# One-block pipeline and resident small vectors in the expert blocks of a graph network with feed-forward layers

## The chip, the core and the metric

The kernel runs on one core of a Trainium2 chip. The metric is the device time of one execution in microseconds (us); the median of three runs of the kernel before is 6280.8 us (6280.06 to 6284.14). One further execution was profiled.

## What is computed

1,875 nodes with 256 features go through four pairs of a graph layer and a feed-forward layer; each result is added to the nodes. Only the four feed-forward layers matter here. They send each token to its experts, and an expert is two matrix products with a function between them:

```python
# first: 936 chosen tokens, one expert, F = 1024
y = einsum('bkh,hd->bkd', gelu(einsum('bkd,dh->bkh', sel, w1) + b1), w2) + b2
# second: one of 8 experts for each token, F = 1024
hmid = relu(einsum('ecd,edf->ecf', buf, w1) + b1); ybuf = einsum('ecf,efd->ecd', hmid, w2) + b2
# third: two of 8 experts, F = 1024, each expert with its own scale and shift in front
xe = xn * ln_g[e] + ln_b[e]; h = gelu(xe @ W1[e] + b1[e]); y = h @ W2[e] + b2[e]
# fourth: two of 16 experts, F = 512
h = relu(x @ w1[e] + b1[e]); expert_out = h @ w2[e] + b2[e]
```

All of it is float32, and so are the weights in memory: for F = 1024 each of an expert's two matrices is 1 MB, for F = 512 it is 512 KB.

## The kernel before

A token's row is scattered to a slot in memory such that each block of 128 slots belongs to one expert (`scatter_tokens`). `expert_blocks` (line 1091) then runs over the blocks, and `combine` gathers the results. There are 8, 22, 38 and 46 blocks in the four layers; `blocks_for` (line 1287) rounds the number for the last three up to an even one. Line by line, one block costs:

- SyncE (`sp`) issues the loads: x (the 128 tokens, line 1135), w1 (1136), b1 (1137), for the third layer also scale and shift (1140), later w2 (1146) and b2 (1147, one row sent to all 128 partitions). The expert's number is read into a register (1126), two blocks at a time.
- TensorE (`pe`) turns x with two transposes (1165), then makes the hidden layer transposed with 8 x 2 matmuls ("up", 1172; 4 x 2 for F = 512) and the result with 8 matmuls ("down", 1181; 4). Each float32 matmul stands in the trace as two instructions, and each transpose too.
- VectorE copies the turned x out of PSUM (1202), or scales and shifts it (1206), and later adds b2 (1212).
- ScalarE adds b1 and applies the function, four 128 x 128 pieces to a bank (1193).
- GpSimd stores the result (1155) and waits for each store to land (1156) before it goes on.

The loop is over pairs of blocks, with two buffers for everything, one for each block of the pair. In a pair TensorE turns both x, then does both ups, then both downs:

```python
with sp.Fori(0, nb // 2) as i:
    ...
    sp.wait_ge(h_ready, i * (2 * banks) + (u + 1) * banks) 
    ...
    sp.wait_ge(y_ready, i * 2 + (u + 1))
```

The first wait (line 1134) stands before x, w1 and b1, the second (line 1145) before w2 and b2. So x and w1 of a block are asked for when ScalarE has finished the same block of the pair before, and w2 when VectorE has added b2 there. All loads of SyncE go down one queue, in the order of their issue.

Of the kernel before, what the change touches and what calls it, by code (L numbers as in the profile page):

```python
# [8 lines left out]
ALU = mybir.AluOpType  # L9
# [3 lines left out]
P = 128  # L13
N = 1875
D = 256
T = (N + P - 1) // P
NP = T * P
# [59 lines left out]
def row(ap):  # L77

    return ap.partition_broadcast(P)
# [378 lines left out]
class Turn:  # L458
# [632 lines left out]
def expert_blocks(nc, g, slots, results, r, w1, b1, w2, b2, func, affine=None):  # L1091


    ne, _, fm = w1.shape
    m_all = fm // P
    banks = m_all // 4
    nb = r.blocks
    assert nb % 2 == 0
    with Phase(nc, "ffn") as ph:
        x = ph.sb("x", [P, 2, D])  # L1100
        w1_sb, w2_sb = ph.sb("w1", [P, 2, 2, fm]), ph.sb("w2", [P, 2, m_all, D])
        b1_sb, b2_sb, aff = ph.sb("b1", [P, 2, m_all]), ph.sb("b2", [P, 2, D]), ph.sb("aff", [P, 2, 4])
        xt = ph.sb("xt", [P, 2, 2, P])
        ht = ph.sb("ht", [P, 2, m_all, P])
        y = ph.sb("y", [P, 2, D])
# [3 lines left out]
        x_in, w1_in, w2_in = ([ph.sem(f"{s}{u}") for u in range(2)] for s in ("x_in", "w1_in", "w2_in"))  # L1109
        turned, xt_ready, h_done, h_ready, y_done, y_ready = (ph.sem(s) for s in ("turned", "xt_ready", "h_done", "h_ready", "y_done", "y_ready"))  # L1110
        stored = [ph.sem(f"stored{u}") for u in range(2)]
        turn, y_free = ph.sem("turn"), ph.sem("y_free")
        block = ph.block()
        n_w1 = 2 if affine is None else 4

        @block.sync
        def _(sp):

            sp.sem_inc(h_ready, 2 * banks)
            sp.sem_inc(y_done, 2)  # L1120
            sp.sem_inc(y_ready, 2)
            sp.sem_inc(y_free, 2)
            registers = [sp.alloc_register(f"{ph.name}_expert{u}") for u in range(2)]
            with sp.Fori(0, nb // 2) as i:
                if ne > 1:
                    sp.load(registers, r.expert[0:1, bass.ds(i * 2, 2)])
                    experts = [sp.snap(e, min_val=0, max_val=ne - 1) for e in registers]
                else:
                    experts = [0, 0]
                for u in range(2):  # L1130
                    one = bass.ds(experts[u], 1)

                    sp.wait_ge(h_ready, i * (2 * banks) + (u + 1) * banks)
                    sp.sem_inc(turn, 1)
                    sp.dma_start(x[:, u, :], slots[bass.ds((i * 2 + u) * P, P), :]).then_inc(x_in[u], 16)
                    sp.dma_start(w1_sb[:, u, :, :], w1[one, :, :].rearrange("a (k p) n -> p (a k) n", p=P)).then_inc(w1_in[u], 16)
                    sp.dma_start(b1_sb[:, u, :], b1[one, :, :].rearrange("a p m -> p (a m)")).then_inc(w1_in[u], 16)
                    if affine is not None:
                        for n in range(2):
                            sp.dma_start(aff[:, u, 2 * n:2 * n + 2], affine[n][one, :, :].rearrange("a p m -> p (a m)")).then_inc(w1_in[u], 16)  # L1140
                for u in range(2):
                    one = bass.ds(experts[u], 1)

                    sp.wait_ge(y_ready, i * 2 + (u + 1))
                    sp.sem_inc(turn, 1)
                    sp.dma_start(w2_sb[:, u, :, :], w2[one, :, :].rearrange("a (k p) n -> p (a k) n", p=P)).then_inc(w2_in[u], 16)
                    sp.dma_start(b2_sb[:, u, :], b2[one, :].rearrange("a n -> (a n)").partition_broadcast(P)).then_inc(w2_in[u], 16)

        @block.gpsimd
        def _(pool):  # L1150
            with pool.Fori(0, nb // 2) as i:
                for u in range(2):
                    pool.wait_ge(y_ready, i * 2 + (u + 3))
                    pool.sem_inc(turn, 1)
                    pool.dma_start(results[bass.ds((i * 2 + u) * P, P), :], y[:, u, :]).then_inc(stored[u], 16)
                    pool.wait_ge(stored[u], i * 16 + 16)
                    pool.sem_inc(y_free, 1)

        @block.tensor
        def _(pe):  # L1160
            with pe.Fori(0, nb // 2) as i:
                for u in range(2):
                    pe.wait_ge(x_in[u], i * 16 + 16)
                    for k in range(2):
                        ins = nc.tensor.transpose(p_x[u][:, 0, k, :], x[:, u, k * P:(k + 1) * P], g.ident[:, :])
                    ins.then_inc(turned, 1)
                for u in range(2):
                    pe.wait_ge(w1_in[u], i * (16 * n_w1) + 16 * n_w1)
                    pe.wait_ge(xt_ready, i * 2 + (u + 1))
                    for m in range(m_all):  # L1170
                        for k in range(2):
                            ins = nc.tensor.matmul(p_h[u][m // 4][:, m % 4, :], w1_sb[:, u, k, m * P:(m + 1) * P], xt[:, u, k, :],  # L1172
                                                   start=(k == 0), stop=(k == 1))
                        if m % 4 == 3:
                            ins.then_inc(h_done, 1)
                for u in range(2):
                    pe.wait_ge(w2_in[u], i * 32 + 32)
                    for m in range(m_all):
                        if m % 4 == 0:
                            pe.wait_ge(h_ready, i * (2 * banks) + (2 * banks + u * banks + m // 4 + 1))  # L1180
                        ins = nc.tensor.matmul(p_y[u][:, 0:D], ht[:, u, m, :], w2_sb[:, u, m, :], start=(m == 0), stop=(m == m_all - 1))  # L1181
                    ins.then_inc(y_done, 1)

        @block.scalar
        def _(act):
            with act.Fori(0, nb // 2) as i:
                for u in range(2):

                    act.wait_ge(y_done, i * 2 + (u + 1))
                    for b in range(banks):  # L1190
                        act.wait_ge(h_done, i * (2 * banks) + (u * banks + b + 1))
                        for m in range(4 * b, 4 * b + 4):
                            ins = nc.scalar.activation(ht[:, u, m, :], p_h[u][b][:, m % 4, :], func, bias=b1_sb[:, u, m:m + 1])  # L1193
                        ins.then_inc(h_ready, 1)

        @block.vector
        def _(v):
            with v.Fori(0, nb // 2) as i:
                for u in range(2):
                    v.wait_ge(turned, i * 2 + (u + 1))  # L1200
                    if affine is None:
                        nc.vector.tensor_copy(xt[:, u, :, :], p_x[u][:, 0, :, :]).then_inc(xt_ready, 1)  # L1202
                    else:
                        v.wait_ge(w1_in[u], i * (16 * n_w1) + 16 * n_w1)
                        for k in range(2):
                            ins = nc.vector.tensor_scalar(xt[:, u, k, :], p_x[u][:, 0, k, :], aff[:, u, k:k + 1], aff[:, u, 2 + k:3 + k],
                                                          ALU.mult, ALU.add)
                        ins.then_inc(xt_ready, 1)
                for u in range(2):
                    v.wait_ge(y_free, i * 2 + (u + 1))  # L1210
                    v.wait_ge(y_done, i * 2 + (u + 3))
                    nc.vector.tensor_tensor(y[:, u, :], p_y[u][:, 0:D], b2_sb[:, u, :], ALU.add).then_inc(y_ready, 1)  # L1212


def combine(nc, g, results, source, r, into, xn=None, guard=False):
# [949 lines left out]
```

## Time and profile before

| | us |
|---|---|
| median of three runs | 6280.8 |
| profiled execution, its time | 6283.56 |
| profiled execution, span of the trace | 6282.0 |
| first layer's blocks: 8, F = 1024 | 2376.7 to 2449 |
| second: 22, F = 1024, 8 experts | 3812.7 to 3992 |
| third: 38, F = 1024, 8 experts, scale and shift | 5026.6 to 5339 |
| fourth: 46, F = 512, 16 experts | 5932.5 to 6198 |

The four stretches together are 829 us, 13% of the span; nothing else in the kernel runs beside them, as each stage ends with a barrier of all engines. Over the whole span TensorE is busy 56%, VectorE 44%, GpSimd 41% and ScalarE 15%. In the rows below an engine's name is PE for matmuls, PEld for the weight loads that overlap them, DVE for VectorE, ACT for ScalarE, POOL for GpSimd, SP for SyncE; a "q" behind it stands for the engine's sequencer.

### The profile page before, as it was taken

Reading aid. Unit: us, or ns where it says so; the run is one execution under the profiler, and the core shown is the slowest. Engines: PE = TensorE matmul, PEld = TensorE weight load, DVE = VectorE, ACT = ScalarE, POOL = GpSimd, SP = SyncE. Lnnn points to the kernel's source line nnn. Section 1 sums busy time; section 2 is a strip of 40 time slices with the busy share of each in tenths; the row PEclk is TensorE's granted clock in tenths of the full one; section 3 lists DMA queues with packets and bytes.
Section 4 is the critical chain, followed back from the end, with each engine's and each line's share of the span. In section 5 each row is a group of like instructions: output and inputs, shape, how many; then the busy total and the mean of one; then the engine's idle time right before and its main releaser. Section 6 shows DMA issues by size and latency. Waiting matters only on the chain. (4 is left out here: it accounts for less than half of the span.)

```text
span 6282.0 us, 82293 instructions
## 1 busy us (share of the span) xinstructions
PE 3501.1 (56%) x18807; PEld 2923.9 (47%) x18808; DVE 2736.3 (44%) x8170; ACT 932.8 (15%) x2389; POOL 2553.3 (41%) x2784
## 2 busy tenths in 40 slices
PE   0266656656656624565665557555555389355473
PEld 0255545545545514453542226455554288355362
DVE  4455555555555571322535661444444311444213
ACT  0122222222222201111001112100000133000020
POOL 1255355445535502445106641266466200565102
PEclk9887778878877767776556668766667599666697
DMA  3322222222222205211002227433333298233384
GB/s 93 81 80 82 60 84 82 63 83 82 76 71 81 80 18 166 45 49 28 1 0 79 84 68 255 156 88 89 82 89 89 64 311 294 88 90 83 124 252 149
DMA packets 415643, 618.71 MB, mean 98 GB/s; under 512 B 127843, under 2 KB 308744, under 8 KB 415048
## 3 DMA queue, kind: packets, MB, share of 16 engines
q0 software_dynamic: 127008, 318.58, 18.5%
q1 hardware_dynamic: 276450, 297.45, 15.0%
q10 hardware_dynamic: 12096, 1.73, 0.2%
q8 instruction: 28, 0.46, 0.0%
q14 instruction: 61, 0.50, 0.0%
HBM read 539.85 MB, written 83.07 MB: 99 GB/s over the span
## 5 line engine op out<-in xcount | busy, mean ns | idle before, releaser
L615 POOL DMA_INDIRECT gine_got<-gine_table,src x1056 | 1000.0, 947 | 1012.5 <-ACT gine_msg L724 433.9
L711 PE MATMUL gine_p_sum<-gine_hot,gine_msg 128*128 128x128 f32 x4224 | 894.8, 348 | 622.3 <-DVE gine_hot L741 321.3
L711 PEld LDWEIGHTS gine_p_sum<-gine_hot,gine_msg 128*128 128x128 f32 x4224 | 755.7, 252 | 762.7 <-ACT gine_msg L724 562.1
L615 POOL DMA_INDIRECT gcn_got<-gcn_table,src x792 | 749.6, 946 | 523.0 <-issue 187.4
L1409 PE MATMUL gcn_p_sum<-gcn_hot,gcn_got 128*128 128x128 f32 x3168 | 663.6, 387 | 519.9 <-DVE gcn_hot L1419 201.5
L1409 PEld LDWEIGHTS gcn_p_sum<-gcn_hot,gcn_got 128*128 128x128 f32 x3168 | 602.1, 288 | 581.4 <-issue 242.9
L745 DVE TENSOR_TENSOR gine_got<-gine_got,gine_p_edge 128x256 f32<-128x256 f32 x1056 | 439.5, 416 | 675.2 <-remote 418.1
L724 ACT ACTIVATE gine_msg<-gine_got 128x256 f32<-128x256 f32 x1056 | 439.9, 417 | 1295.4 <-DVE gine_got L745 862.7
L1427 DVE TENSOR_TENSOR gcn_acc<-gcn_acc,gcn_p_sum 128x256 f32 x792 | 332.9, 420 | 567.9 <-PE gcn_p_sum L1409 211.0
L752 DVE TENSOR_TENSOR stack_acc<-stack_acc,gine_p_sum 128x256 f32 x1056 | 438.0, 415 | 2.7 <-DVE stack_acc L752 0.5
L615 POOL DMA_INDIRECT attend_got<-h_table,hrow x264 | 258.5, 979 | 394.5 <-SPq L51 247.5
L1172 PE MATMUL ffn_p_h<-ffn_xt,ffn_w 128*128 128x128 f32 x2912 | 358.8, 286 | 46.0 <-DVE ffn_xt L1202 26.5
L1172 PEld LDWEIGHTS ffn_p_h<-ffn_xt,ffn_w 128*128 128x128 f32 x2912 | 348.7, 201 | 57.9 <-DVE ffn_xt L1202 33.4
L702 PE MATMUL gine_p_edge<-gine_w_a,attrs_t 128*128 128x256 bf16 x1056 | 350.5, 332 | 35.2 <-issue 25.9
L703 PE MATMUL gine_p_edge<-gine_w_b,attrs_t 128*128 128x256 bf16 x1056 | 350.0, 331 | 0.0
L741 DVE TENSOR_SCALAR gine_hot<-iota_free,dst 128x128 f32<-128x128 f32 x1056 | 311.9, 295 | 84.6 <-issue 53.2
L615 POOL DMA_INDIRECT score_got<-src_table,hrow x264 | 251.5, 953 | 225.6 <-DVEq L1740 151.3
L2004 PE MATMUL attend_p_sum<-attend_msg,attend_hot 128*128 128x265 f32 x528 | 232.5, 576 | 191.5 <-DVE attend_msg L2027 133.5
L1212 DVE TENSOR_TENSOR ffn_y<-ffn_p_y,ffn_b 128x256 f32<-128x256 f32 x114 | 48.4, 425 | 656.9 <-PE ffn_p_y L1181 586.4
L1181 PE MATMUL ffn_p_y<-ffn_w,ffn_ht 128*128 128x256 f32 x1456 | 326.5, 380 | 10.3 <-DMA ffn_b<-in_L_ffn_b 10.0
L1419 DVE TENSOR_SCALAR gcn_hot<-iota_free,dst,weight 128x128 f32<-128x128 f32 x792 | 277.1, 351 | 104.3 <-issue 57.0
L1193 ACT ACTIVATE ffn_ht<-ffn_p_h,ffn_b 128x128 f32<-128x128 f32 x728 | 207.6, 368 | 596.6 <-PE ffn_p_h L1172 596.6
(373 smaller groups left out, 4055.8 us busy)
## 6 DMA issues: line engine op xcount, KB each, us to landing
ffn_w<-in_L_ffn_W SPq DMA_DIRECT2D x76, 1024.0 KB
ffn_w<-in_L_ffn_w SPq DMA_DIRECT2D x60, 1024.0 KB, 6.5
ffn_w<-in_L_ffn_w SPq DMA_DIRECT2D x92, 512.0 KB
gine_got<-gine_table,src POOLq DMA_INDIRECT x1056
h_table<-score_rows SPq DMA_DIRECT2D x15, 1024.0 KB
ffn_b<-in_L_ffn_b SPq DMA_DIRECT2D x114, 128.0 KB, 8.5
gcn_got<-gcn_table,src POOLq DMA_INDIRECT x792
gine_table<-ln_rows SPq DMA_DIRECT2D x8, 768.0 KB, 4.0
```

The source lines that it names most:

```text
L615: pool.indirect_dma_start(got[:, u, :], None, table, bass.IndirectOffsetOnAxis(ap=rows[:, c:c + 1], axis=0)).then_inc(gathered[u], 16)
L702: nc.tensor.matmul(p_edge[u % 4][:, 0:D], a, w_a[:, :], start=True, stop=False)
L703: nc.tensor.matmul(p_edge[u % 4][:, 0:D], a, w_b[:, :], start=False, stop=True).then_inc(edge_done, 1)
L711: ins = nc.tensor.matmul(p_sum[u % 4][:, half * P:(half + 1) * P], msg[:, u % U, half * P:(half + 1) * P], hot[:, u % U, :], start=True, s ...
L724: nc.scalar.activation(msg[:, u, :], got[:, u, :], ACT.Relu).then_inc(msg_ready, 1)
L741: nc.vector.tensor_scalar(hot[:, u, :], g.iota_free[:, :], g.dst[:, bass.ds(i * U + u, 1)], None, ALU.is_equal).then_inc(hot_ready, 1)
L745: nc.vector.tensor_tensor(got[:, u, :], got[:, u, :], p_edge[u % 4][:, 0:D], ALU.add).then_inc(summed, 1)
L752: nc.vector.tensor_tensor(a, a, p_sum[u % 4][:, 0:D], ALU.add).then_inc(added, 1)
L1172: ins = nc.tensor.matmul(p_h[u][m // 4][:, m % 4, :], w1_sb[:, u, k, m * P:(m + 1) * P], xt[:, u, k, :], start=(k == 0), stop=(k == 1))
L1181: ins = nc.tensor.matmul(p_y[u][:, 0:D], ht[:, u, m, :], w2_sb[:, u, m, :], start=(m == 0), stop=(m == m_all - 1))
L1409: ins = nc.tensor.matmul(p_sum[u % BANKS][:, half * P:(half + 1) * P], got[:, u, half * P:(half + 1) * P], hot[:, u, :], start=True, stop= ...
L1427: nc.vector.tensor_tensor(a, a, p_sum[u % BANKS][:, 0:D], ALU.add).then_inc(added, 1)
```

## The change

`expert_blocks` loses its loops over pairs: every block is written out, n = 0 to nb - 1. `blocks_for` no longer rounds up, so the third layer has 37 blocks and the fourth 45. b1, b2, scale and shift of all experts are loaded once at the start; ScalarE and VectorE read an expert's number into a register of their own and index the resident vectors by it. x and the results get four buffers, and GpSimd waits for the stores at the end alone. TensorE's order is turn 0, turn 1, up 0, and then for each n: turn n + 2, up n + 1, down n. SyncE waits for TensorE's own events instead of ScalarE's and VectorE's. In VectorE's part, take(n) is the copy (or the scaling) of the turned x of block n. The core of the diff (the loop bodies that go can be read in the listing above; the matmuls themselves do not change):

```diff
-    assert nb % 2 == 0
+    XB = 4
...
+        def expert(eng, register, n):
+            if ne == 1:
+                return bass.ds(0, 1)
+            eng.load([register], r.expert[0:1, n:n + 1])
+            return bass.ds(eng.snap(register, min_val=0, max_val=ne - 1), 1)
...
+            def load_x(n):
+                if n >= XB:
+                    sp.wait_ge(turned, n - XB + 1)
+                sp.dma_start(x[:, n % XB, :], slots[n * P:(n + 1) * P, :]).then_inc(x_in[n % XB], 16)
+            def load_w1(n):
+                one = expert(sp, registers[0], n)
+                if n >= 2:
+                    sp.wait_ge(h_done, (n - 1) * banks)
+                sp.dma_start(w1_sb[:, n % 2, :, :], w1[one, :, :].rearrange("a (k p) n -> p (a k) n", p=P)).then_inc(w1_in[n % 2], 16)
+            def load_w2(n):
+                one = expert(sp, registers[1], n)
+                if n >= 2:
+                    sp.wait_ge(y_done, n - 1)
+                sp.dma_start(w2_sb[:, n % 2, :, :], w2[one, :, :].rearrange("a (k p) n -> p (a k) n", p=P)).then_inc(w2_in[n % 2], 16)
+            load_x(0)
+            load_w1(0)
+            sp.dma_start(b1_sb[:, :, :], b1.rearrange("a p m -> p a m")).then_inc(small_in, 16)
+            sp.dma_start(b2_sb[:, :, :].rearrange("p a n -> p (a n)"), row(b2.rearrange("a n -> (a n)"))).then_inc(small_in, 16)
+            if affine is not None:
+                for k in range(2):
+                    sp.dma_start(aff[:, k, :, :], affine[k].rearrange("a p m -> p a m")).then_inc(small_in, 16)
+            for n in range(1, 3):
+                load_x(n)
+            for n in range(1, nb + 1):
+                if n < nb:
+                    load_w1(n)
+                if n + 2 < nb:
+                    load_x(n + 2)
+                load_w2(n - 1)
...
         @block.gpsimd
...
+            for n in range(nb):
+                pool.wait_ge(y_ready, n + 1)
+                pool.dma_start(results[n * P:(n + 1) * P, :], y[:, n % XB, :]).then_inc(stored[n % XB], 16)
...
         @block.tensor
...
+            def down(n):
+                pe.wait_ge(w2_in[n % 2], 16 * (n // 2 + 1))
+                if n >= 2:
+                    pe.wait_ge(y_ready, n - 1)
...
+            turn(0)
+            turn(1)
+            up(0)
+            for n in range(nb):
+                if n + 2 < nb:
+                    turn(n + 2)
+                if n + 1 < nb:
+                    up(n + 1)
+                down(n)
...
         @block.scalar
...
+            act.wait_ge(small_in, small)
+            for n in range(nb):
+                one = expert(act, register, n)
+                if n >= 2:
+                    act.wait_ge(y_done, n - 1)
...
         @block.vector
...
+            v.wait_ge(small_in, small)
+            take(0)
+            take(1)
+            for n in range(nb):
+                if n + 2 < nb:
+                    take(n + 2)
+                one = expert(v, registers[1], n)
+                if n >= XB:
+                    v.wait_ge(stored[n % XB], 16 * (n // XB))
+                v.wait_ge(y_done, n + 1)
...
 def blocks_for(choices, experts):
-    need = (NP * choices + experts * (P - 1)) // P
-    return need + need % 2
+    return (NP * choices + experts * (P - 1)) // P
```

## Rows read from the trace of the kernel before

**Rows 1.** Windows of second and fourth layer: start:end, length, busy of each engine, clock, DMA share, GB/s

```profile
...
3812.70:3992.00 179.30, 165.20 (x1100) 152.48 (x1100) 17.33 (x44) 50.19 (x176) 11.97 (x22) 0.97 0.93 306
3850.00:3950.00 100.00, 96.79 (x668) 89.66 (x667) 10.49 (x27) 30.44 (x108) 7.02 (x13) 1.00 1.00 327
...
5950.00:6150.00 200.00, 154.07 (x926) 133.95 (x924) 27.70 (x70) 41.04 (x144) 18.92 (x35) 0.94 0.84 259
...
```

**Rows 2.** PE by line in the fourth layer: busy, mean ns, idle before, what ended it

```profile
...
L1172 PE MATMUL ffn_p_h<-ffn_xt,ffn_w 128*128 128x128 f32 x736 | 100.6, 301 | 22.3 <-DVE ffn_xt L1202 20.5 <-DMA ffn_b<-in_L_ffn_b 1.8
L1181 PE MATMUL ffn_p_y<-ffn_w,ffn_ht 128*128 128x256 f32 x368 | 86.1, 384 | 10.3 <-DMA ffn_b<-in_L_ffn_b 10.0
L1165 PE MATMUL ffn_p_x<-ident,ffn_x 128*128 128x128 f32 x92 | 19.3, 295 | 83.4 <-DMA ffn_x<-relu_slots 83.1
```

**Rows 3.** Waits of SP's queue over the whole span: total us, times, longest

```profile
...
SPq L1134 <- ACT ffn_ht L1193: 170.3, 91, 3.8
SPq L1145 <- DVE ffn_y L1212: 119.9, 65, 5.4
...
SPq L51 <- DMA relu_slots<-zero_row: 18.4, 1, 18.4
...
```

**Rows 4.** Timeline of PE in the second layer, one pair: start, us, [idle before]

```profile
...
3882.69 7.41 PE L1172 MATMUL ffn_p_h<-ffn_xt,ffn_w 128*128 128x128 f32 x64 [0.46 <-DVE ffn_xt L1202]
3889.94 7.07 PE L1181 MATMUL ffn_p_y<-ffn_w,ffn_ht 128*128 128x256 f32 x32
3896.85 0.60 PE L1165 MATMUL ffn_p_x<-ident,ffn_x 128*128 128x128 f32 x4
...
```

**Rows 5.** Timeline of PE in the third layer, between two pairs

```profile
...
5129.80 0.60 PE L1165 MATMUL ffn_p_x<-ident,ffn_x 128*128 128x128 f32 x4
5131.37 5.85 PE L1172 MATMUL ffn_p_h<-ffn_xt,ffn_w 128*128 128x128 f32 x50 [0.98 <-DVE ffn_xt L1206]
```

**Rows 6.** Timeline of PE in the fourth layer, its shortest pair

```profile
...
6049.61 0.92 PE L1165 MATMUL ffn_p_x<-ident,ffn_x 128*128 128x128 f32 x4
6050.74 3.84 PE L1172 MATMUL ffn_p_h<-ffn_xt,ffn_w 128*128 128x128 f32 x32 [0.20 <-DVE ffn_xt L1202]
6054.41 3.62 PE L1181 MATMUL ffn_p_y<-ffn_w,ffn_ht 128*128 128x256 f32 x16
6057.87 0.38 PE L1165 MATMUL ffn_p_x<-ident,ffn_x 128*128 128x128 f32 x2
...
```

**Rows 7.** Timeline of all engines at the start of the fourth layer's blocks

```profile
...
5934.35 0.34 SPq L1135 DMA_DIRECT2D ffn_x<-relu_slots  x1
...
5937.33 0.69 PE L1165 MATMUL ffn_p_x<-ident,ffn_x 128*128 128x128 f32 x2 [1.92 <-DMA ffn_x<-relu_slots]
...
5937.81 5.07 PE L1172 MATMUL ffn_p_h<-ffn_xt,ffn_w 128*128 128x128 f32 x32
...
```

**Rows 8.** DMA of 2303 to 2308 (a row sent to all partitions): busy tenths, queue

```profile
...
DMA  0000000009992097992949499793946100000000
...
q1 hardware_dynamic: 144, 0.98, 53.3%
...
```

**Rows 9.** DMA of 2532 to 2545 (pieces of 32 bytes): busy tenths, packets

```profile
...
DMA  0000377777777777777989999999999999920000
...
DMA packets 15488, 0.49 MB, mean 38 GB/s; under 512 B 15488, under 2 KB 15488, under 8 KB 15488
...
```

**Rows 10.** Register loads of SP and DVE by source line: ns min/median/max

```profile
...
L1126 SPq TENSOR_LOAD <-moe_expert x23: 469/834/862, 5931.7 to 6173.0; - x23
...
L603 DVEq TENSOR_LOAD <-chunk_tile x198: 15/849/871, 297.4 to 5790.8; - x198
...
```

**Rows 11.** End of the fourth layer's blocks: last addition on DVE, last store on POOL

```profile
...
6191.70 0.42 DVE L1212 TENSOR_TENSOR ffn_y<-ffn_p_y,ffn_b 128x256 f32<-128x256 f32 x1 [2.00 <-POOLq L1157]
...
6195.58 0.54 POOL L1155 DMA_DIRECT2D relu_results<-ffn_y  x1 [2.36 <-DMA relu_results<-ffn_y]
```

**Rows 12.** Timeline of PE in a stage that is written out without a loop

```profile
...
745.38 13.11 PE L793 MATMUL mlp_p_h<-mlp_w,mlp_z 128*128 128x256 f32 x60
...
```

More of the change, by code:

```diff
@@ L1112, in expert_blocks @@
-        turn, y_free = ph.sem("turn"), ph.sem("y_free")
+        stored = [ph.sem(f"stored{u}") for u in range(XB)]
         block = ph.block()
-        n_w1 = 2 if affine is None else 4
+        small = 32 if affine is None else 64
+        def expert(eng, register, n):
[3 more added lines that the diff above has]
+            return bass.ds(eng.snap(register, min_val=0, max_val=ne - 1), 1)
         @block.sync
         def _(sp):
[L1119 to L1122, printed above, removed]
@@ L1123, in _ @@
             registers = [sp.alloc_register(f"{ph.name}_expert{u}") for u in range(2)]
[L1124 to L1147, printed above, removed]
@@ L1159, in _ @@
+            for u in range(XB):
+                if u < nb:
+                    pool.wait_ge(stored[u], 16 * len(range(u, nb, XB)))
         @block.tensor
         def _(pe):
-            with pe.Fori(0, nb // 2) as i:
-                for u in range(2):
-                    pe.wait_ge(x_in[u], i * 16 + 16)
-                    for k in range(2):
[L1165 to L1182, printed above, removed]
@@ new lines, in turn, with up @@
+            def turn(n):
+                pe.wait_ge(x_in[n % XB], 16 * (n // XB + 1))
+                for k in range(2):
+                    ins = nc.tensor.transpose(p_x[n % 2][:, 0, k, :], x[:, n % XB, k * P:(k + 1) * P], g.ident[:, :])
+                ins.then_inc(turned, 1)
+            def up(n):
+                pe.wait_ge(w1_in[n % 2], 16 * (n // 2 + 1))
+                pe.wait_ge(xt_ready, n + 1)
+                for m in range(m_all):
+                    for k in range(2):
+                        ins = nc.tensor.matmul(p_h[n % 2][m // 4][:, m % 4, :], w1_sb[:, n % 2, k, m * P:(m + 1) * P], xt[:, n % 2, k, :],
+                                               start=(k == 0), stop=(k == 1))
+                    if m % 4 == 3:
+                        ins.then_inc(h_done, 1)
@@ new lines, in down @@
+            def down(n):
+                pe.wait_ge(w2_in[n % 2], 16 * (n // 2 + 1))
+                if n >= 2:
+                    pe.wait_ge(y_ready, n - 1)
+                for m in range(m_all):
+                    if m % 4 == 0:
+                        pe.wait_ge(h_ready, n * banks + m // 4 + 1)
+                    ins = nc.tensor.matmul(p_y[n % 2][:, 0:D], ht[:, n % 2, m, :], w2_sb[:, n % 2, m, :], start=(m == 0), stop=(m == m_all - 1))
+                ins.then_inc(y_done, 1)
+            turn(0)
@@ L1184, in _ @@
+            turn(1)
[6 more added lines that the diff above has]
+                down(n)
         @block.scalar
         def _(act):
[L1186 to L1194, printed above, removed]
+            register = act.alloc_register(f"{ph.name}_act_expert")
@@ L1196, in _ @@
         @block.vector
         def _(v):
[L1198 to L1212, printed above, removed]
+            registers = [v.alloc_register(f"{ph.name}_dve_expert{u}") for u in range(2)]
@@ new lines, in take @@
+            def take(n):
+                one = expert(v, registers[0], n) if affine is not None else None
+                v.wait_ge(turned, n + 1)
+                if affine is None:
+                    nc.vector.tensor_copy(xt[:, n % 2, :, :], p_x[n % 2][:, 0, :, :]).then_inc(xt_ready, 1)
+                    return
+                for k in range(2):
+                    ins = nc.vector.tensor_scalar(xt[:, n % 2, k, :], p_x[n % 2][:, 0, k, :], aff[:, 0, one, k:k + 1].rearrange("p a m -> p (a m)"),
+                                                  aff[:, 1, one, k:k + 1].rearrange("p a m -> p (a m)"), ALU.mult, ALU.add)
+                ins.then_inc(xt_ready, 1)
@@ new lines, in _ @@
+            v.wait_ge(small_in, small)
[8 more added lines that the diff above has]
+                v.wait_ge(y_done, n + 1)
+                nc.vector.tensor_tensor(y[:, n % XB, :], p_y[n % 2][:, 0:D], b2_sb[:, one, :].rearrange("p a n -> p (a n)"), ALU.add).then_inc(y_ready, 1)
```

26 lines of the change are left out of this document (12 added, 14 removed).

## The prediction

> **What bounds the kernel now.** I read the windows of the four stretches first: which engine fills them, and is the DMA full? In the second layer TensorE is busy 97 of 100 us in the middle of the stage and the DMA share is 1.00; in the fourth it is busy 154 of 200 us at a share of 0.84 [rows 1]. So the three layers with F = 1024 have hardly any idle TensorE to give back, and the fourth has a quarter. The lines of the fourth layer say where TensorE sits idle: before the transposes for x (83.4 us, the time ahead of the stage included), before the ups for a copy that those late transposes delay (22.3), before the downs for b2, the last of the loads of a pair (10.3) [rows 2]. The waits of SyncE's queue say why: 91 times it sat until ScalarE, 65 times until VectorE had finished [rows 3]. Loads are asked for late, at the end of a chain, and then in a bunch.
>
> The timelines give the least that a block can cost. F = 1024: a pair spends 7.25 us in the ups (3882.69 to 3889.94), 6.91 in the downs and 0.60 in the transposes, and 0.46 waiting for VectorE's copy [rows 4], 15.22 in all. Without the wait a block is (7.25 + 6.91 + 0.60) / 2 = 7.38 us. In the third layer that wait is 0.98, as VectorE scales in two instructions [rows 5]. F = 512: the shortest of the 23 pairs takes 8.26 us, of which 3.67 are ups, 3.46 downs and 0.60 transposes; without the rest a block is 3.87 [rows 6]. The stage's mean is far from it: from the first up at 5937.81 [rows 7] to the last addition at 6191.70 [rows 11] 253.9 us, 5.52 a block.
>
> **The change, part by part.** The sum is made against the profiled execution, 6283.56, which is 2.8 above the median.
>
> *The pipeline.* Turn n + 2 and up n + 1 stand between VectorE's copy and its use, so 0.46 a pair goes away: 10 later pairs of the second layer give 4.6, 3 of the first 1.4, and 18 of the third, at 0.98, 17.6. (The first pair of a stage waits for its loads and is counted below.) SyncE now waits for up n - 2 and down n - 2 themselves. From the end of up n - 2 TensorE has down n - 3, a turn, up n - 1, down n - 2 and a turn to do before it needs w1 of block n: 11.1 us for F = 1024, and (3.46 x 2 + 3.67 + 0.60 x 2) / 2 = 5.9 for F = 512. A load must be issued and land in that time. x of 128 KB, queued behind one w1, took 3.0 from issue to use [rows 7]; 512 KB more at the 327 GB/s of [rows 1] are 1.6, so about 4.6 with a busy queue. It fits, with about 1.3 to spare for F = 512 and 5 or so for F = 1024, where w1 is twice as long.
>
> *The fourth layer's block* is therefore between 3.87 (no wait is left) and what the DMA allows. Its share of 0.84 over 200 us and 35 stores is 4.80 us of the 16 engines for a block [rows 1]; b2, of 128 KB in 1,408, no longer goes with each, which leaves 4.36. That is an upper bound, as the second layer shows a share of 1.00 with no matmul waiting for a load: part of a packet's time is queueing. I take the middle, 4.1. 45 blocks are 184.5, and 1.2 for the first up at the lower clock (5.07 against 3.84) [rows 6, 7] makes 185.7: 68.2 less than 253.9.
>
> *One block less.* The third layer saves 7.4 on top; the fourth's is in its sum. Clearing 128 KB less of slots in each is 18.4 x 128 / 5,888 = 0.4 [rows 3], twice: 0.8.
>
> *Small vectors at the start.* All of b1, b2, scale and shift stand in SyncE's queue between w1 of block 0 and x of block 1, and TensorE turns block 1 before up 0. So what they take moves the whole stage. b2 is sent to 128 partitions: 0.98 MB took 23 busy slices of 0.125 us, 2.9 us [rows 8]; 8 experts' 1.05 MB are 3.1, 16 experts' 2.10 MB 6.2, one expert's 0.4. The others are pieces of 8 to 32 bytes, one for each partition and expert: 15,488 such took 32 slices of 0.325, 0.67 ns each [rows 9]; 1,024 are 0.7 (second), 3,072 are 2.1 (third), 2,048 are 1.4 (fourth), less 0.1 to 0.3 for the first block's own that went before. Start: +0.4, +3.7, +4.9, +7.5, in sum 16.5. Below it is zero, if x of block 1 lands beside them; nothing would make it a gain.
> The Trainium skill, DMA: Bandwidth & Descriptors (Specifications), speaks against such pieces: under 512 bytes the engine does a read-modify-write. Were each charged as 512 bytes at 327 GB/s, 1.6 ns, the pieces would cost 5.6 us more in sum, by my estimate, and the time 6200; the trace's 0.67 ns does not bear that out.
>
> *Tail.* In the fourth layer GpSimd issued the last store 3.9 us after the last addition began, behind the landing of older ones [rows 11]; four buffers without that wait leave about 1: 2.9 saved. In the other three the last additions lie far enough apart.
>
> *At nothing.* The register loads: 0.47 to 0.86 us each on SyncE and 0.85 for twelve registers on VectorE [rows 10]. VectorE and ScalarE do them while TensorE is in up n + 1; VectorE would be late only if two loads (up to 1.7), the copy and the addition (0.42 [rows 11] each, about) outlast a block, and 2.5 is less than 3.87. SyncE has two loads (up to 1.7) and three issues for each block, at 0.34 [rows 7] and some 0.2 for the address and the wait around each, by my estimate 1.6 in all: 3.3 of 3.87 for F = 512, tight, but the load comes ahead of the wait. What is queued behind SyncE's new waits is only the next load, which is needed later. The wait of down n for the addition of n - 2 is an up old.
>
> Sum: fourth -68.2 + 7.5 - 2.9 = -63.6; third -17.6 - 7.4 + 4.9 = -20.1; second -4.6 + 3.7 = -0.9; first -1.4 + 0.4 = -1.0; slots -0.8. Together -86.4: 6197.2 for the profiled execution, **6194** beside the median.
>
> **Rivals.** *The fourth layer still waits for loads.* One SyncE queue with 3.3 us of work in 3.87, and w2 behind w1 behind x: if a landing takes 6 or 7 us under load, a block goes at 5.0 to 5.5 and only the other parts are left: 6194 + 45 x 0.9 to 1.4 = 6235 to 6257. For it: its pairs now swing from 8.3 to 15, always on loads. Against: they come bunched now, and spread out then. 14%.
> *TensorE bounds everything and the start costs nothing:* block at 3.87 (-10.4), small vectors beside w1 (-16.5): 6167. For it: three layers already run so. Against: rows 7 show x of block 1 landing behind w1 of block 0, in order. Half of it, 6184 or 6178, lies within my forecast. 12%.
> *Slower: the code no longer loops.* 112 blocks are written out, for F = 1024 each with 50 matmuls and 50 weight loads (1,100 of each in 22 blocks [rows 1]), and all of it must be fetched by the same DMA that carries the weights at a share near 1. If TensorE stands still for one fetch in each block, at the 3.0 us of a load behind a busy queue [rows 7], it is 112 x 3.0 = 336 us: 6530. It decides from 86 / 112 = 0.8 us a block. Against: a stage without a loop ran 60 matmuls and their weight loads in 13.11 us, 0.22 each, the pace of the downs [rows 4, 12]. 4%.
> The Trainium skill, Runtime: NRT & Kernel Launch (Instruction fetch mechanics), says that straight code is fetched ahead in blocks of 256 instructions and that taken branches are what breaks the fetching; by that rule this rival costs nothing, and rows 12 agree.
> *It does not do what it says:* the loads in event order wait for one another after all (w2 of n - 1 stands behind w1 of n, which waits for an up), so that TensorE waits once more per block in all layers, by 0.46 as now: the gains of the first three go except the block, and the fourth is at 4.36. 6194 + 23.6 + 11.7 = 6229. 8%.
>
> **How the numbers follow.** The forecast, 62%, has its own range from the fourth layer's block (3.87 to 4.36: -10 to +12), from the start, of which half may be hidden (-8), and from 0.1 us that each of the 112 blocks may lose where TensorE passes from one product to the other, more often than now (+11): 6176 to 6217. To hold 8 in 10 I reach to the other cases: down to 6170, up to 6232. A measurement of this kernel can tell about 0.2%, 12.6 us, from no change. All cases but the slower one, and a small remainder of the first rival, gain more than that: faster 0.95, same 0.01, slower 0.04.
>
> **What would show it.** Right: transposes and ups follow one another in the large layers at 7.38 a block without a wait for VectorE; in the fourth, blocks at 3.9 to 4.4; the first up of the second to fourth layers later by 4 to 8 us, ended by x. Wrong: idle time of TensorE before ups or downs that ends with weights in the fourth layer (first rival), gaps that no semaphore ends (fetching), or a first up as early as now (small vectors cost nothing).

## The result and the profile after

The changed kernel takes 6168.6 us, median of 8 runs (6161.66 to 6172.88); the kernel before took 6280.43 in as many runs beside it (6271.92 to 6284.14). The ratio is 0.9823, with an interval of 0.9812 to 0.9833. That is a gain of 111.8 us where 86.4 were forecast; the time lies 1.4 us below the low end of the range. The profiled execution took 6173.93 us (span 6172.2), 109.6 less than the one of before.

I cut each stage of both traces at the same events: the last scatter into the slots, the issue of the first x, the first up on TensorE, TensorE's end, and the first gather of the results. In us, before to after:

| | last scatter to first x | first x to first up | first up to TensorE's end | end to first gather | sum |
|---|---|---|---|---|---|
| first layer | 4.78 to 4.11 | 6.45 to 8.54 | 61.84 to 60.16 | 5.09 to 4.70 | -0.65 |
| second | 5.75 to 4.11 | 6.92 to 10.45 | 168.66 to 160.74 | 6.20 to 5.90 | -6.34 |
| third | 6.62 to 5.34 | 7.96 to 11.82 | 299.90 to 270.70 | 7.53 to 7.09 | -27.06 |
| fourth | 6.95 to 5.32 | 5.28 to 12.18 | 253.15 to 180.27 | 11.62 to 7.72 | -71.51 |
| change | -5.2 | +16.4 | -111.7 | -5.0 | -105.6 |

The other 4 us of the profiled pair lie between the first layer's first gather and the second layer's last scatter (1356.8 to 1352.6), in stages that the diff does not touch; in four kernels below that ran on one chip (E, F, G, I) the same stretch takes from 1345.8 to 1353.4. In the kernels below the four stages alone are compared, as these runs were made on other chips, where the kernel before took 6229, 6278 and 6212 us.

The windows of the stages after (start:end, length, busy of PE, PEld, DVE, ACT and POOL, clock, DMA share, GB/s) answer to [rows 1]:

```profile
3850.00:3950.00 100.00, 100.00 (x695) 93.69 (x695) 10.59 (x28) 31.92 (x112) 7.55 (x14) 1.00 0.98 328
5050.00:5250.00 200.00, 200.00 (x1376) 187.06 (x1376) 31.48 (x82) 62.83 (x220) 14.57 (x27) 1.00 0.97 328
5920.00:6080.00 160.00, 154.05 (x1052) 141.23 (x1051) 30.74 (x81) 45.60 (x160) 21.58 (x40) 1.00 0.99 330
```

TensorE is never idle in the second and third layer, and in the fourth it is busy 96% where it was 77%, at a DMA share that rose from 0.84 to 0.99. The timeline of PE in the second layer (start, us, [idle before]) answers to [rows 4]:

```profile
...
3868.74 3.62 PE L1195 MATMUL ffn_p_y<-ffn_w,ffn_ht 128*128 128x256 f32 x16
3872.20 0.38 PE L1175 MATMUL ffn_p_x<-ident,ffn_x 128*128 128x128 f32 x2
3872.42 3.74 PE L1183 MATMUL ffn_p_h<-ffn_xt,ffn_w 128*128 128x128 f32 x32
3875.99 3.62 PE L1195 MATMUL ffn_p_y<-ffn_w,ffn_ht 128*128 128x256 f32 x16
3879.45 0.38 PE L1175 MATMUL ffn_p_x<-ident,ffn_x 128*128 128x128 f32 x2
...
```

Read the distances of the starts, not the durations, which overlap: turn 0.22 (3872.20 to 3872.42), up 3.57, down 3.46, and the next turn 7.25 after the last. This block is 0.13 shorter than the 7.38 that I called its least cost. In the fourth layer 27 of 43 blocks, from turn to turn, run in 3.73 or 3.74, and the others wait. PE's lines over the stage (busy, mean ns, idle before, what ended it) answer to [rows 2]:

```profile
L1183 PE MATMUL ffn_p_h<-ffn_xt,ffn_w 128*128 128x128 f32 x720 | 90.1, 279 | 1.0 <-DMA ffn_w<-in_L_ffn_w 0.8
L1195 PE MATMUL ffn_p_y<-ffn_w,ffn_ht 128*128 128x256 f32 x360 | 86.3, 382 | 5.6 <-DMA ffn_w<-in_L_ffn_w 5.5
...
```

The waits of the ups for a copy (22.3 us) and of the downs for b2 (10.3) are gone; what is left are waits for the weights, 6.3 us. PE's timeline there, with one such wait, answers to [rows 6]:

```profile
...
5979.32 1.95 PE L1183 MATMUL ffn_p_h<-ffn_xt,ffn_w 128*128 128x128 f32 x16
5981.11 1.89 PE L1195 MATMUL ffn_p_y<-ffn_w,ffn_ht 128*128 128x256 f32 x8
5982.84 0.38 PE L1175 MATMUL ffn_p_x<-ident,ffn_x 128*128 128x128 f32 x2
5983.05 1.95 PE L1183 MATMUL ffn_p_h<-ffn_xt,ffn_w 128*128 128x128 f32 x16
5985.95 1.99 PE L1195 MATMUL ffn_p_y<-ffn_w,ffn_ht 128*128 128x256 f32 x8 [0.95 <-DMA ffn_w<-in_L_ffn_w]
...
```

The first block stands at 3.73 (5979.32 to 5983.05, up, down and turn); the next loses a microsecond to its w2. SyncE had issued that w2 at 5979.43, so 6.5 us passed to the end of the wait. The start of the fourth layer, all engines, answers to [rows 7]:

```profile
5892.60 0.34 SPq L1130 DMA_DIRECT2D ffn_x<-relu_slots  x1
5893.44 0.39 SPq L1136 DMA_DIRECT2D ffn_w<-in_L_ffn_w  x1
5893.88 0.46 SPq L1146 DMA_DIRECT2D ffn_b<-in_L_ffn_b  x1
5894.39 2.67 SPq L1147 DMA_DIRECT2D ffn_b<-in_L_ffn_b  x1
...
5897.11 0.91 SPq L1130 DMA_DIRECT2D ffn_x<-relu_slots  x2
...
5903.93 0.42 DVE L1232 COPY ffn_xt<-ffn_p_x 128x256 f32<-128x256 f32 x1 [54.34 <-DMA ffn_b<-in_L_ffn_b]
...
5904.30 0.69 PE L1175 MATMUL ffn_p_x<-ident,ffn_x 128*128 128x128 f32 x2 [8.91 <-DMA ffn_x<-relu_slots]
...
5904.78 3.62 PE L1183 MATMUL ffn_p_h<-ffn_xt,ffn_w 128*128 128x128 f32 x16
...
```

TensorE sits 8.91 us until x of block 1 lands behind b2, and VectorE sits until b2 itself has landed: two gates that open within 0.4 us of each other. The last additions and stores, GpSimd's timeline at the end of the fourth layer, answer to [rows 11]:

```profile
6083.56 0.54 POOL L1164 DMA_DIRECT2D relu_results<-ffn_y  x1 [2.97 <-DVE ffn_y L1249]
6085.98 0.54 POOL L1164 DMA_DIRECT2D relu_results<-ffn_y  x1 [1.88 <-DVE ffn_y L1249]
...
```

The last store now waits for the addition alone. SyncE's waits over the whole span answer to [rows 3]:

```profile
SPq L1136 <- PE ffn_p_h L1183: 245.0, 103, 10.4
SPq L1142 <- PE ffn_p_y L1195: 164.4, 99, 6.9
```

SyncE waits longer than before (409 us against 290), which costs nothing by itself: it now waits for TensorE's own events and asks as soon as a buffer is free. In the fourth layer the median w1 goes out 0.17 us after the end of the up that frees its buffer.

### The profile page after: what moved, and what is told of

Same layout as the page of the kernel before. It is cut to its first block and busy times, and to the rows that moved or that the text cites. A ratio compares the mean times of both kernels' runs of the same rounds, so it can differ in the third digit from the quotient of the medians.

```text
span 6172.2 us, 80629 instructions
## 1 busy us (share of the span) xinstructions
PE 3460.5 (56%) x18731; PEld 2896.3 (47%) x18732; DVE 2732.7 (44%) x8165; ACT 903.1 (15%) x2356; POOL 2552.3 (41%) x2782
## 3 DMA queue, kind: packets, MB, share of 16 engines
q10 hardware_dynamic: 12096, 1.73, 0.2%
```

## The experiments

**A. Block number rounded up again** (everything else as after):

```diff
-    return (NP * choices + experts * (P - 1)) // P
+    need = (NP * choices + experts * (P - 1)) // P
+    return need + need % 2
```

> The changed kernel (6168.6) with the rounding to an even number of blocks put back: 38 and 46 blocks in the third and fourth layer. If a block costs what the trace after shows (7.25 us for F = 1024, about 3.97 for F = 512) plus 0.4 of slot clearing in each: +12.0, 6181. If a spared block was worth what a block cost before (7.87 and 5.5): +14, 6183. If the last block hides behind the others' loads: +6 or less.

Ratio 0.9838 (0.9816 to 0.9859). The four stages take 769.5 us in place of 759.1: third layer +7.1 (294.95 to 302.08), fourth +2.7, the others within 0.5. The third layer's block is worth its 7.25; the fourth's +2.7 is less than a block of 4.0, about within what its waits for weights scatter by: the same loop over 45 blocks took 180.27 after and 178.93 in D. So the block less of the third layer is confirmed, and the two together are about a tenth of the gain.

**B. SyncE waits for ScalarE and VectorE again**, in the new order of work:

```diff
-                    sp.wait_ge(h_done, (n - 1) * banks)
+                    sp.wait_ge(h_ready, (n - 1) * banks)
...
-                    sp.wait_ge(y_done, n - 1)
+                    sp.wait_ge(y_ready, n - 1)
```

> The changed kernel with SyncE waiting for ScalarE (all pieces of block n - 2) before w1 and for VectorE's addition before w2, as before the change; the order of the loads stays. Theory that the budget decides: w1 comes about 1.5 us later, of 5 us to spare for F = 1024 and about 1 for F = 512, so three layers stay as they are and the fourth's block goes from 3.97 to about 4.3: +15, 6184. Rival, the order of the loads alone did it: +0 to 3, 6170. Rival, the events did most of it: the fourth layer goes back towards 5 a block, +45, 6214.

Ratio 0.9839 (0.9822 to 0.9857). From first up to TensorE's end the fourth layer takes 195.16 in place of 180.27, +14.9; the other three change by less than 0.4. PE's lines in the fourth layer (a stretch that leaves out the stage's first two ups) show where:

```profile
L1195 PE MATMUL ffn_p_y<-ffn_w,ffn_ht 128*128 128x256 f32 x354 | 87.2, 389 | 5.2 <-DMA ffn_w<-in_L_ffn_w 4.6
L1183 PE MATMUL ffn_p_h<-ffn_xt,ffn_w 128*128 128x128 f32 x688 | 86.0, 278 | 7.0 <-DMA ffn_w<-in_L_ffn_w 6.8
```

Now the ups wait for weights too, 6.8 us where it was 0.8. This is the prediction's budget at work: where a block is 3.74 the load's time from event to landing just fits, and a later event shows; where a block is 7.25, there are microseconds to spare. It does not show one for one: w1 went out 1.50 us after the end of its up (median) in place of 0.17, w2 0.99 after its down in place of 0.17, and a block grew by 0.33; only 8 of 43 blocks still run in 3.73 or 3.74. Nor do the brackets hold it all: the idle time shown grew by 5.6 of the 14.9, and the rest lies in the turns, ups and downs beside the waits.

**C. Each block is turned only just before its own up**, without the turn two blocks ahead:

```diff
             turn(0)
-            turn(1)
             up(0)
             for n in range(nb):
-                if n + 2 < nb:
-                    turn(n + 2)
                 if n + 1 < nb:
+                    turn(n + 1)
                     up(n + 1)
                 down(n)
```

(and the copies on VectorE in the same order)

> The changed kernel with the turn of block n + 1 directly before its up, so that the copy out of PSUM lies between them for each block; all else stays. Theory that the copy's wait is what the pipeline removed: about 0.5 for each of 30 blocks, 1.0 for 37, 0.4 for 45: +70, 6239; and an up that follows such a wait takes 3.62 instead of 3.57, as the pipe fills again. Rival, TensorE is ahead enough that only part shows: +20, 6190.

Ratio 1.0037 (1.0023 to 1.0052): all of the gain is gone, and 0.4% more. The stages take 889.9, +130.8: +6.5, +23.5, +62.1 and +38.7. Timeline of PE in the second layer:

```profile
3785.53 0.38 PE L1175 MATMUL ffn_p_x<-ident,ffn_x 128*128 128x128 f32 x2
3786.74 3.81 PE L1183 MATMUL ffn_p_h<-ffn_xt,ffn_w 128*128 128x128 f32 x32 [0.83 <-DVE ffn_xt L1230]
3790.39 3.62 PE L1195 MATMUL ffn_p_y<-ffn_w,ffn_ht 128*128 128x256 f32 x16
3793.85 0.38 PE L1175 MATMUL ffn_p_x<-ident,ffn_x 128*128 128x128 f32 x2
...
```

The sign was as the theory had it, the size nearly twice what I gave (130.8 against 70). The wait shown is 0.83, yet the block grew from 7.25 to 8.32: from turn to up it is 1.21 in place of 0.22, and the up itself 3.65 in place of 3.57. A wait costs more than its bracket: the transposes' own end, which nothing covers, and a slower first product (0.18 us to the next one instead of 0.11). The same two pieces stand in the pairs of before [rows 4] and made my least block too dear.

**D. x of blocks 1 and 2 ahead of the small vectors:**

```diff
             load_w1(0)
+            for n in range(1, 3):
+                load_x(n)
             sp.dma_start(b1_sb[:, :, :], b1.rearrange("a p m -> p a m")).then_inc(small_in, 16)
...
-            for n in range(1, 3):
-                load_x(n)
```

> The changed kernel with x of blocks 1 and 2 asked for ahead of the small vectors; nothing else. My prediction said that x of block 1, standing behind the small vectors in the queue, holds up the first up. If so, the first ups come 3 to 7 us earlier: -14, 6155. Rival: VectorE waits for all small vectors itself before its first copy, so the first up does not move, or comes later by the 0.4 to 0.8 of the two x: 0 to +3, 6170.

Ratio 0.9818 (0.9799 to 0.9837). No gain: from the first x to the first up 9.34, 10.74, 12.30 and 12.40 in place of 8.54, 10.45, 11.82 and 12.18; the stages are 758.8. The start of the fourth layer shows why:

```profile
5846.60 0.69 PE L1175 MATMUL ffn_p_x<-ident,ffn_x 128*128 128x128 f32 x2 [2.16 <-DMA ffn_x<-relu_slots]
...
5853.50 0.76 DVE L1232 COPY ffn_xt<-ffn_p_x 128x256 f32<-128x256 f32 x2 [54.92 <-DMA ffn_b<-in_L_ffn_b]
...
5854.07 3.75 PE L1183 MATMUL ffn_p_h<-ffn_xt,ffn_w 128*128 128x128 f32 x16 [6.78 <-DVE ffn_xt L1232]
```

x of block 1 is turned 7 us earlier, and the up waits all the same, now for VectorE, which waits for all small vectors before its first copy. The prediction named x as the only gate of the start.

**E. Both gates opened:** a semaphore for each kind, scale and shift ahead of x 1, b1 behind it, b2 behind the first w2; VectorE waits for b2 only before its first addition.

```diff
             load_x(0)
             load_w1(0)
...
+            load_x(1)
+            sp.dma_start(b1_sb[:, :, :], b1.rearrange("a p m -> p a m")).then_inc(small_in, 16)
+            load_x(2)
...
                 load_w2(n - 1)
+                if n == 1:
+                    sp.dma_start(b2_sb[:, :, :].rearrange("p a n -> p (a n)"), row(b2.rearrange("a n -> (a n)"))).then_inc(b2_in, 16)
...
-            v.wait_ge(small_in, small)
+            if affine is not None:
+                v.wait_ge(aff_in, 32)
...
+                if n == 0:
+                    v.wait_ge(b2_in, 16)
```

> The changed kernel with the small vectors behind what the first up needs: scale and shift directly after w1 of block 0, then x of block 1, b1, x of block 2; b2 after w2 of block 0; ScalarE waits for b1, VectorE for scale and shift, and for b2 only before its first addition. If both gates of the first up (x of block 1 in the queue, VectorE's wait) are the small vectors, x of block 0 to first up goes back from 10.5 to 7 us in the second layer, 11.8 to about 9.5 in the third, 12.2 to about 6 in the fourth: -12, of which the fourth may give back 3 to 5 when b2 (2 MB) then stands before w1 of block 2. Ratio to the kernel before about 0.981, against 0.9823. Rival, the delay only moves to the first weights because the DMA is full from the start: under -3.

Ratio 0.9806 (0.9793 to 0.982). The stages take 747.2, -11.9. First x to first up: 6.43, 6.77, 8.55 and 5.88, that is the values of before within 0.6. So the start's price in the prediction is confirmed by taking it away (-15.4 of the +16.4). The fourth layer gives 4.0 of its 6.3 back later (first up to end 184.29). Its start:

```profile
5883.32 0.69 PE L1175 MATMUL ffn_p_x<-ident,ffn_x 128*128 128x128 f32 x2 [2.55 <-DMA ffn_x<-relu_slots]
...
5883.80 3.62 PE L1183 MATMUL ffn_p_h<-ffn_xt,ffn_w 128*128 128x128 f32 x16
...
5895.45 0.42 DVE L1252 TENSOR_TENSOR ffn_y<-ffn_p_y,ffn_b 128x256 f32<-128x256 f32 x1 [7.14 <-DMA ffn_b<-in_L_ffn_b]
...
5896.77 2.65 PE L1183 MATMUL ffn_p_h<-ffn_xt,ffn_w 128*128 128x128 f32 x16 [4.12 <-DMA ffn_w<-in_L_ffn_w]
```

The first up comes sooner, but the third waits 4.12 for weights that stand behind b2. In the third layer the 2,048 pieces of scale and shift still stand ahead of x of block 1, and its first up is 0.6 later than before.

**F. Three buffers for w1 and w2 in the fourth layer**, small vectors as after:

```diff
+    WB = 3 if fm == 512 else 2
...
-                if n >= 2:
-                    sp.wait_ge(h_done, (n - 1) * banks)
+                if n >= WB:
+                    sp.wait_ge(h_done, (n - WB + 1) * banks)
```

> The changed kernel with three buffers for w1 and w2 in the fourth layer instead of two. Theory A, a load's latency against its budget (5.75 us) makes the 17 waits for weights left there: they go, and the block falls from 3.97 to 3.74: up 0 to the end of TensorE 180 to about 171. Theory B, bytes: 1.31 MB a block at the 330 GB/s that the middle of the stage shows are 3.97 us, so the stage is bound by the DMA's rate: at most -3, waits in other places, share and GB/s as before.

Ratio 0.9801 (0.9788 to 0.9815). First up to end of the fourth layer: 170.04 in place of 180.27. A window of it:

```profile
5895.00:6055.00 160.00, 160.00 (x1115) 149.06 (x1115) 32.23 (x85) 49.16 (x172) 23.00 (x43) 1.00 1.01 346
```

TensorE is busy 160 of 160 us: 1,115 instructions, at 26 a block (16 for the up, 8 for the down, and 2 for the turn, as a transpose stands in the trace as one instruction) 42.9 blocks, 3.73 each. The same bytes come at 346 GB/s. So after the change it was the time from event to landing that limited the fourth layer, not bytes, though the DMA share read 0.99.

**G. Small vectors with each block as before, in the new order** (b1 behind w1, b2 behind w2, scale and shift behind x; SyncE waits as in B, since the buffers of b1 and b2 are read by ScalarE and VectorE, so B is what it compares with):

```diff
-                    sp.wait_ge(h_done, (n - 1) * banks)
+                    sp.wait_ge(h_ready, (n - 1) * banks)
...
+                sp.dma_start(b1_sb[:, n % 2, :], b1[one, :, :].rearrange("a p m -> p (a m)")).then_inc(w1_in[n % 2], 16)
...
+                sp.dma_start(b2_sb[:, n % 2, :], b2[one, :].rearrange("a n -> (a n)").partition_broadcast(P)).then_inc(w2_in[n % 2], 16)
```

> The one-block pipeline, but b1, b2, scale and shift loaded for each block again (b1 with w1, b2 with w2, scale and shift with x), two buffers, and SyncE waiting for ScalarE and VectorE as the second experiment does. The start goes back to about 7, 8 and 6 us from x to first up: -12 in sum. Theory B, bytes: 2.49 MB a block at 330 GB/s are 7.55 us instead of 7.25 in the layers with F = 1024, +20 over 67 blocks, and 1.44 MB are 4.37 in the fourth: about as in the second experiment, or a little more. Theory A, only latency counts: the layers with F = 1024 keep 7.25, as 5 us are to spare, and the fourth goes to 4.4 or more, as SyncE issues five loads a block.

Ratio 0.9859 (0.9844 to 0.9874). Against B, first up to end: +0.7, +2.5, +4.9 and +16.6 (211.74 against 195.16); first x to first up: -1.3, -3.8, -3.0 and -6.5. A window of the fourth layer, and from the waits:

```profile
5920.00:6080.00 160.00, 140.11 (x912) 124.28 (x912) 26.49 (x70) 39.93 (x140) 18.87 (x35) 1.00 0.98 313
```
```profile
PE ffn_p_y L1197 <- DMA ffn_b<-in_L_ffn_b: 26.1, 30, 2.7
```

The downs wait 30 times for b2. Beside B, resident vectors pay in the fourth layer only, 10.0 us after their start is paid; in the other three the two ways lie within 2 us of each other. They are also what lets SyncE wait for TensorE's events, worth another 14.5 us in the fourth layer (219.98 in B, 205.49 after).

**H. GpSimd waits for each store to land again:**

```diff
                 pool.dma_start(results[n * P:(n + 1) * P, :], y[:, n % XB, :]).then_inc(stored[n % XB], 16)
+                pool.wait_ge(stored[n % XB], 16 * (n // XB + 1))
```

> Edit: GpSimd waits for each store to land before it issues the next one, as in the kernel before. Theory (the tail term of the prediction): only the fourth layer's end moves, since there a block of 3.97 us is short against the landing of a store; from TensorE's last matmul to the first gather 7.7 us should become about 11.6, as before the change (+3.9), and the other three layers stay (within 0.4). Rival: with four result buffers the stores keep up anyhow and the tail of before came from late additions; then nothing moves anywhere. A third way: VectorE's addition waits for a buffer (four of them, each held longer), which would show as waits of VectorE for stores and longer TensorE stretches.

One execution, 6129.36 beside 6212.15 of the kernel before on that chip. Fourth layer: TensorE's end to first gather 15.05 in place of 7.72, and first up to end 187.21 in place of 180.27; together +14.2. The other layers: +0.3, 0.0 and -1.5. From the waits of the fourth layer:

```profile
POOL relu_results L1164 <- DMA relu_results<-ffn_y: 158.2, 43, 5.4
DVE ffn_y L1250 <- DMA relu_results<-ffn_y: 95.5, 28, 4.9
...
PE ffn_p_h L1184 <- DVE ffn_xt L1233: 8.6, 16, 1.6
```

The median store, of the 22 whose landing the trace shows, lands 4.0 us after its issue. One at a time, that is longer than a block of 3.74: GpSimd falls behind, VectorE waits for a result buffer 28 times and copies x late, so that 16 ups wait for the copy, and the backlog is paid once more at the end. The third way in the expectation came with the first: at the new pace stores that don't wait are worth 14.2 us, not the 2.9 that I gave them from the tail of before, whose blocks of 5.5 hid them.

**I. E and F together.**

> The two before the last together: small vectors late and three buffers in the fourth layer. Theory A: -12 - 9 = -21 against the changed kernel, ratio 0.979. Theory B: about -10, ratio 0.981, since the bytes of the fourth layer are the same and the earlier start only lets the DMA begin sooner.

Ratio 0.9791 (0.9777 to 0.9804), the fastest here: 6148.88 beside 6278.43, and 18.5 us less in the four stages than after (740.65). The fourth layer's whole stage is 195.39, as in F alone (195.30): its first up comes 6.6 sooner, the stretch after it is 6.7 longer. Its only waits for b2 and weights:

```profile
DVE ffn_y L1253 <- DMA ffn_b<-in_L_ffn_b: 7.2, 1, 7.2
...
PE ffn_p_h L1184 <- DMA ffn_w<-in_L_ffn_w: 4.3, 1, 4.3
...
PE ffn_p_y L1196 <- DMA ffn_w<-in_L_ffn_w: 0.8, 1, 0.8
```

**J. I, with one expert's b2 sent in the fourth layer:**

```diff
+    b2_rows = 1 if fm == 512 else ne
...
-                    sp.dma_start(b2_sb[:, :, :].rearrange("p a n -> p (a n)"), row(b2.rearrange("a n -> (a n)"))).then_inc(b2_in, 16)
+                    sp.dma_start(b2_sb[:, 0:b2_rows, :].rearrange("p a n -> p (a n)"), row(b2[0:b2_rows, :].rearrange("a n -> (a n)"))).then_inc(b2_in, 16)
```

> Edit against the version with three weight buffers in the fourth layer and small vectors asked for late: in the fourth layer only one expert's b2 is sent to the partitions (128 KB in place of 2.1 MB) and every block adds that one; so 15 of 16 experts' b2 are left out there. Question: why late small vectors gain nothing in the fourth layer when it has three weight buffers (its first up comes 6.6 us sooner, its TensorE stretch is 6.7 longer). Theory A: the 2 MB of b2 then stand among the first weights and take their 6 us of DMA there; without them the stretch goes from 176.7 to about 170.5 and the stage gains some 6 us. Theory B: the start is bound by the filling of three weight buffers whatever stands between; the stretch stays within 2 us of 176.7. First, second and third layers: unchanged within 1 us.

One execution, 6090.78 beside 6212.15. First up to end of the fourth layer 171.69 in place of 176.73, -5.0; the first up stays where it was (5.77), and the wait of 4.3 has shrunk to 0.9. The other fifteen experts' b2 are left out of this kernel. Theory A, a little under its size: with three buffers the 2 MB of b2 take their time among the first weights wherever they stand, so that moving them only moves the wait.

## Why the prediction was right and where it failed

| term, us | forecast | measured |
|---|---|---|
| first up to TensorE's end: first layer | -1.4 | -1.7 |
| second | -4.6 | -7.9 |
| third (copy and one block less) | -25.0 | -29.2 |
| fourth | -68.2 | -72.9 |
| first x to first up, four layers | +16.5 | +16.4 |
| what stands ahead of the first x | 0 | -5.2 |
| tails | -2.9 | -5.0 |
| slots; after: all else outside the stages | -0.8 | about -4 |

Direction and order of the parts came as forecast, and so did the main mechanism: loads asked for earlier, copies off TensorE's path (B and C). Four sizes did not, and all four miss on the same side: the forecast of -86.4 is 23 short of the profiled pair's -109.6. The start's mechanism was half right, and the time a load takes was too short.

**The least cost of a block** is the step that failed, as the term that was mis-sized most: 7.38 and 3.87 were taken from pairs that had just waited, so they held a refill (the up after a wait 3.65 instead of 3.57) and an end of transposes that nothing covered (0.60 a pair instead of 2 x 0.22). The runs showed 7.25 and 3.74. For the 67 blocks of the first three layers 0.13 is 8.7 us, and their stretches were missed by 7.8 (0.3, 3.3 and 4.2). The range had put this uncertainty on the other side only (0.1 us a block lost where products follow one another).

**The fourth layer's block** I took at 4.1, the middle of 3.87 and 4.36. Without the slower first up (3.62 at a granted clock of 0.50, in place of 1.95 at 1.00) it came to (180.27 - 1.7) / 45 = 3.97, that is 3.74 and 0.23 for the waits. The middle had allowed the same 0.23 above 3.87, which is luck, as its upper end did not hold; so the miss of this stretch (180.3 in place of 185.7) is the least cost again: 45 x 0.13 = 5.9. The upper end was no bound of the chip: the same loads went at 3.73 a block with three buffers (F). What decided was the other argument, the budget of 5.9 us from the end of an up to the need of its buffer; B confirms it (+14.9 in the fourth layer alone), F too. But "It fits, with about 1.3 to spare" was too hopeful: the sum had 4.6 for a load, and eight of those that TensorE waited for took 5.8 to 7.2 us from their issue to the end of the wait. F shows what that cost, 10.2 us.

**The start** was right in sum, +16.4 against 16.5, but that is luck in part: the first layer came to +2.1 in place of 0.4, the other three to 3.5, 3.9 and 6.9 in place of 3.7, 4.9 and 7.5. "Nothing would make it a gain" was wrong, and so was the single gate. With the loop went the set-up and the register reads ahead of the first x: 0.7 to 1.6 us a stage, 5.2 in all, which the sum left out. And D shows that x of block 1 was only one of two gates. In the first layer E takes the delay away (6.43), but what in 128 KB of b2 takes 2.1 us stays open; in four more kernels with that start (A, B, F, H) it is 1.8 to 3.2.
The Trainium skill, DMA: Bandwidth & Descriptors (Specifications), has every piece under 512 bytes pay a read-modify-write; at my estimate of 1.6 ns each the start would have cost 22.1. The trace does not agree: it cost 16.4, and 2.1 of that are the first layer's, which has hardly any pieces; the other three cost 14.3, a little less than the 16.1 by 0.67 ns a piece, although [rows 9] is a store to memory and these are loads.

**The tail** was right for the fourth layer in kind (-3.9 against -2.9; from the last addition to the last store, as the forecast counted it, 3.9 to 0.7); the other three gained 0.3 to 0.4 each. H shows that the same edit carries far more than a tail, since the new pace would not have been reached with stores one by one.

**At nothing** was right in the loop: in the fourth layer SyncE, which reads the register before it waits, still waited for TensorE before 42 of the 43 loads of w1 and 38 of the 43 of w2 that have an event to wait for, so there the reads cost no time. (At the start one read stands between the first x and w1, 0.28 us in the fourth layer.) They were cheaper than the rows of two and twelve registers [rows 10] made them (minimum/median/maximum ns):

```profile
L1118 SPq TENSOR_LOAD <-moe_expert x90: 264/271/448, 5893.0 to 6076.0; - x90
L1118 DVEq TENSOR_LOAD <-moe_expert x45: 299/305/330, 5908.8 to 6082.9; - x45
L1118 ACTq TENSOR_LOAD <-moe_expert x45: 273/281/555, 5903.9 to 6077.9; - x45
```

**The rivals.** "TensorE bounds everything and the start costs nothing" named a time, 6167, that lies 1.6 us from the result, and neither of its two conditions held: the start cost 16.4, and the fourth layer waited. The first rival's waits for weights are in the trace, and so are its landings of 6 to 7 us, but in a few blocks only: 6.3 us of idle time, 10.2 by F, where it had 41 to 63. "It does not do what it says" fell: no up waits for VectorE in the second layer, one for 0.2 us in the third. The slower one fell as well: the code did grow, in the profile's queues of instructions (packets, MB, share) from 28 and 61 packets to

```profile
q8 instruction: 61, 1.00, 0.1%
q14 instruction: 87, 0.71, 0.0%
```

and TensorE is busy 200 of 200 us while straight code runs.
The Trainium skill, Runtime: NRT & Kernel Launch (Instruction fetch mechanics), says that straight code is fetched ahead of the engine; the trace agrees, with 33 more packets on one queue, 26 on the other and no idle TensorE in the second layer.

Left open: the 4 us outside the four stages, which are of the size by which the same stretch differs between profiles. Nothing in the diff but the cleared slots works outside them. The wait for their clearing went from 18.4 to 18.0 in the fourth layer and from 16.2 to 15.0 in the third, but the stretches that hold it, from one layer's gather to the next one's last scatter, changed by 0.0 and +0.3; so the 0.8 forecast for it did not show.

## What to carry to other kernels

Take the least cost of a step from a stretch in which nothing waits, or subtract what a wait adds beyond its bracket; a step measured beside a stall holds part of the stall. When a loop gets faster, price each serial chain beside it (one store after another, one load from event to landing) against the new pace, not the old one: the waiting stores, worth 2.9 us by the blocks of 5.5, were worth 14.2 at blocks of 4.0. Before a load is moved forward, list every engine that waits at the start; with two gates, opening one gives nothing.

## What the hardware showed that I had not expected

- A wait on TensorE costs more than the idle time shown. In the fourth layer after, the wait of 0.95 put the down 2.90 behind its up instead of 1.79 (+1.11), and the down then took 1.84 instead of 1.73 (the next turn starts at 5987.79): 1.22 in all. In the second layer of C a bracket of 0.83 cost 1.07 a block.
- A DMA share of 0.99 was no limit. The fourth layer moved 330 GB/s at 0.99 with two weight buffers and 346 at 1.01 with three; with part of the vectors left out (J), a window shows 352.

```profile
5835.00:5995.00 160.00, 158.09 (x1099) 146.87 (x1098) 31.76 (x84) 48.12 (x169) 22.87 (x42) 1.00 1.02 352
```

- One register read from SBUF takes 0.27 us on SyncE (median), where the two at a time of before took 0.47 and more [rows 10].
